# A graph network of four edge stages: the norm's factors by a power on GpSimd, and the third convolution in three staged parts

**Trace summary.** How to read it: one execution, slowest core, us unless ns; L and a number is a source line. 1 busy time by engine, 2 the same in 40 slices (tenths; PEclk the granted TensorE clock), 3 DMA queues, 4 the chain that set the end, 5 groups by cost and what they waited for, 6 DMA issues and landing times. The chain is left out here.

```text
span 8607.4 us, 146704 instructions
## 1 busy us (share of the span) xinstructions
PE 5549.2 (64%) x35290; PEld 5027.7 (58%) x35290; DVE 6335.9 (74%) x28321; ACT 3996.4 (46%) x10871; POOL 2390.6 (28%) x3234
## 2 busy tenths in 40 slices
PE   3777777777444467776661355588787787766665
PEld 3666666666333356666661354577776777756665
DVE  5999999999666656666768778777776777755555
ACT  3777777777555544444441111233333333333333
POOL 3555543333445411111110000112121121133333
PEclk9888888888666667777775566699998898987887
DMA  2222221111344421111110233323332333222222
GB/s 58 66 63 61 61 62 62 63 61 63 79 99 108 105 56 49 43 49 43 50 42 16 66 88 90 79 72 70 72 72 67 72 72 73 65 64 63 68 67 57
DMA packets 1108388, 567.68 MB, mean 66 GB/s; under 512 B 458057, under 2 KB 1097923, under 8 KB 1108210
## 3 DMA queue, kind: packets, MB, share of 16 engines
q1 hardware_dynamic: 1009912, 492.65, 23.0%
q0 software_dynamic: 71200, 57.71, 3.1%
q10 hardware_dynamic: 27200, 16.49, 0.6%
HBM read 375.39 MB, written 236.76 MB: 71 GB/s over the span
## 5 line engine op out<-in xcount | busy, mean ns | idle before, releaser
L1877 POOL DMA_INDIRECT l_xs<-D,l_slot x600 | 601.5, 1002 | 2726.0 <-DMA l_attr<-attr 2566.5
L1014 PE MATMUL nodes_b_y<-w_sc_m,nodes_tm 128*128 128x128 f32 x2352 | 589.6, 335 | 405.7 <-ACT nodes_tm L929 401.4
L1014 PEld LDWEIGHTS nodes_b_y<-w_sc_m,nodes_tm 128*128 128x128 f32 x2352 | 386.3, 206 | 556.5 <-ACT nodes_tm L929 556.3
L929 ACT ACTIVATE nodes_tm<-nodes_b_t 128x384 f32<-128x384 f32 x1176 | 520.3, 486 | 295.0 <-PE nodes_b_t L1007 281.5
L796 DVE BATCH_NORM_STATS2 nodes_st<-nodes_pre 128x6 f32<-128x160 f32 x2352 | 591.0, 314 | 63.0
L641 POOL TENSOR_SCALAR nodes_z<-nodes_xin,nodes_entry 128x64 f32<-128x64 f32 x784 | 352.6, 450 | 1005.5 <-DVE nodes_entry L801 1005.5
L1142 POOL DMA_INDIRECT att_xr<-in_xa,att_eint x200 | 207.2, 1036 | 1281.9 <-DMA att_attr<-attr 1229.6
L923 ACT ACTIVATE nodes_z<-nodes_pre,nodes_mv 128x160 f32<-128x160 f32 x1568 | 540.4, 425 | 0.0
L842 DVE SCALAR_TENSOR_TENSOR nodes_pre<-nodes_b_y,nodes_ac,nodes_z 128x160 f32<-128x160 f32 x1568 | 489.1, 371 | 41.7 <-PE nodes_b_y L1016 28.7
L1003 PE MATMUL nodes_b_t<-w_ident,nodes_z 128*128 128x128 f32 x1176 | 356.6, 303 | 214.3 <-POOL nodes_z L642 213.0
L1015 PE MATMUL nodes_b_y<-w_sc_b_m,nodes_tm 128*128 128x128 f32 x2352 | 486.4, 291 | 0.0
(11 more groups left out here) (360 smaller groups left out, 20126.9 us busy)
## 6 DMA issues: line engine op xcount, KB each, us to landing
nodes_xin<-in_xa SPq DMA_DIRECT2D x392, 161.0 KB
out_x<-nodes_ob SPq DMA_DIRECT2D x392, 160.0 KB, 1.8
l_xd<-D SPq DMA_DIRECT2D x300, 163.0 KB, 3.1
B<-sources_x SPq DMA_DIRECT2D x300, 160.0 KB, 3.0
l_xs<-B SPq DMA_DIRECT2D x300, 160.0 KB
l_row<-dst_row SPq DMA_DIRECT2D x300, 128.5 KB
D<-l_xo SPq DMA_DIRECT2D x200, 163.0 KB, 2.7
D<-upd_x SPq DMA_DIRECT2D x100, 163.0 KB, 4.4
```

The costliest lines, as they stand in the source:

```text
L929: act.activation(tm[b][:, :], b_t[s][:, 0:3 * P], ACT.Copy).then_inc(turned_out[b], 1)
L1014: pe.matmul(yy[:, 0:P], tm[b][:, 0:P], wm[0][:, :], start=True, stop=True)
L1877: pool.indirect_dma_start(xs[b][:, k, :], None, d[f"D{l}"], bass.IndirectOffsetOnAxis(ap=meta[b][:, k, M_REP:M_REP + 1].bitcast(I32), axis=0),
```

**Timings so far.**

- time, median of 3 runs: 8587.82 us (8577.94 to 8600.88)
- the profiled execution: its own time, its span: 8609.07 us, 8607.4 us
- busy share of the span: TensorE, VectorE, ScalarE, GpSimd: 64%, 74%, 46%, 28%
- mean granted clock of TensorE, share of full speed: 0.791
- `conv3`, from one first scan (L2357, at 8115.86 us) to the next (at 8156.91 us): 41.05 us

**Task.**

```python
def _layernorm(x, axis=-1, eps=1e-05):
    m = jnp.mean(x, axis=axis, keepdims=True)
    v = jnp.var(x, axis=axis, keepdims=True)
    return (x - m) / jnp.sqrt(v + eps)
# layer 0, ahead of the attention: scalars s (64), vectors v (32 x 3)
s_n = (s - mu) * jax.lax.rsqrt(var + EPS) * gamma_s + beta_s
rms = jnp.sqrt(jnp.mean(jnp.sum(v * v, axis=-1), axis=-1, keepdims=True) + EPS)
v_n = v / rms[..., None] * gamma_v[None, :, None]
# the layers
x = _layernorm(x + _L0_gnn_ref(x, ...))
x = _layernorm(x + _L1_gnn_ref(x, ...))
x = _layernorm(x + _L2_gnn_ref(x, ...))
x = _layernorm(x + _L3_gnn_ref(x, ...))
```

**Patch.** The attention stage, the update and the convolutions get their factors from GpSimd, which raises variance plus epsilon to the power -0.5. The square on ScalarE takes the mean's scale along. `Norm` works on two places at a time. In `conv3` TensorE is ordered by `staged` too, the `xd` loads wait only for the sum of the iteration before, and the scatter's indices are loaded from GpSimd's own queue.

```diff
 # attend0
+                def inverses(i):                     # GpSimd, after the gathers of iteration i
+                    for b in range(PLACES):
+                        free(pool, xn_s[b], i)
+                        free(pool, xn_v[b], i)
+                        apart(pool, aggr[b], i + 1, passed)
+                    pool.tensor_scalar(ves[:, 0, :, :], mvs[:, :, :, 1], EPS, None, ALU.add).then_inc(ve_done, 1)
+                    for b in range(PLACES):
+                        apart(pool, squares[b], i + 1, passed)
+                    pool.tensor_scalar(ves[:, 1, :, :], sss[:, :, :], EPS, None, ALU.add).then_inc(ve_done, 1)
+                    apart(pool, ve_done, 2 * i + 2, passed)
+                    for r in range(2):
+                        pool.tensor_tensor(rss[:, r, :, :], ves[:, r, :, :], w["half"][:, :, :], ALU.pow).then_inc(scl, 1)
-                def inverses(i):                     # VectorE
-                    dve.wait_ge(roots, i + 1)
-                    dve.reciprocal(rss[:, :, :, :], sds[:, :, :, :]).then_inc(scl, 1)
-                def deviations(i):                   # ScalarE, between values(i - 1) and last_products(i - 1)
-                    act.activation(sds[:, 1, :, :], sss[:, :, :], ACT.Sqrt, bias=w["eps"][:, 0:1], scale=1.0 / CV)
-                    act.activation(sds[:, 0, :, :], mvs[:, :, :, 1], ACT.Sqrt, bias=w["eps"][:, 0:1]).then_inc(roots, 1)
 # Norm, in update0, conv and conv3
-        for b in range(PLACES):
-            dve.wait_ge(self.roots[b], n)
-            dve.reciprocal(self.rs[b][:, :], self.sd[b][:, :]).then_inc(self.scl[b], 1)
-        for b in range(PLACES):
-            dve.wait_ge(self.scl[b], n)
-            dve.scalar_tensor_tensor(self.nb[b][:, :], self.mv[b][:, :, 0], -1.0, self.rs[b][:, :],
-                                     ALU.mult, ALU.mult).then_inc(self.nbd[b], 1)
-    def scalar_roots(self, act, n, eps):
-        for b in range(PLACES):
-            act.wait_ge(self.aggr[b], n)
-            act.activation(self.sd[b][:, :], self.mv[b][:, :, 1], ACT.Sqrt, bias=eps).then_inc(self.roots[b], 1)
+    def pool_factors(self, pool, i, applied, half):
+        for a in range(2):
+            bs = slice(2 * a, 2 * a + 2)
+            for b in (2 * a, 2 * a + 1):
+                free(pool, applied[b], i)
+                apart(pool, self.aggr[b], i + 1, self.passed)
+            pool.tensor_scalar(self.ve[:, bs, :], self.mv[:, bs, :, 1], EPS, None, ALU.add)
+            pool.tensor_scalar(self.nm[:, bs, :], self.mv[:, bs, :, 0], -1.0, None, ALU.mult).then_inc(self.scl[a], 1)
+            apart(pool, self.scl[a], 2 * i + 1, self.passed)
+            pool.tensor_tensor(self.rs[:, bs, :], self.ve[:, bs, :], half[:, bs, :], ALU.pow).then_inc(self.scl[a], 1)
+            apart(pool, self.scl[a], 2 * i + 2, self.passed)
+            pool.tensor_tensor(self.nb[:, bs, :], self.nm[:, bs, :], self.rs[:, bs, :], ALU.mult).then_inc(self.nbd[a], 1)
 # conv3: SyncE
-                        free(sp, stored[b], 32 * i)
                         free(sp, pre_done[b], i)
-                        sp.dma_start(last[b][:, :, :], tiles_of(d["meta"], at, K)).then_inc(xd_in[b], 16)
 # conv3: GpSimd
                 def scatters(i):
+                    for b in range(PLACES):
+                        free(pool, stored[b], 32 * i)
+                        pool.dma_start(last[b][:, :, :], tiles_of(d["meta"], pos(i, b), K)).then_inc(last_in[b], 16)
...
                 gathers(0)
-                with pool.Fori(1, iters) as i:
+                gathers(1)
+                norm.pool_factors(pool, 0, xo_done, w["half"][:, :, 0:PAIR])
+                scatters(0)
+                with pool.Fori(2, iters) as i:
                     gathers(i)
+                    norm.pool_factors(pool, i - 1, xo_done, w["half"][:, :, 0:PAIR])
                     scatters(i - 1)
 # conv3: TensorE, body(i) cut into sources, messages and update
-                body(0)
-                with pe.Fori(1, iters) as i:
-                    body(i)
+                staged(pe, iters, sources, update, messages)
```

More of the change, by code:

```diff
@@ L472, in load_weights @@
     eps = tile("eps", [P, 5])
+    half = tile("half", [P, PLACES, 2 * PAIR])
     big = [w[n] for n in w if n.endswith("_m") or n.endswith("_r")]
@@ L515, in _ @@
                 dve.memset(slots[:, :], d["E_pad"] + 1).then_inc(slots_set, 1)
+                dve.memset(half[:, :, :], -0.5)
                 dve.memset(eps[:, 0:1], EPS)
@@ L1048, in attend0 @@
         mvs, sss = A.sb("mv", [P, PLACES, 2 * K, 2]), A.sb("ss", [P, PLACES, 2 * K])
-        sds, rss = A.sb("sd", [P, 2, PLACES, 2 * K]), A.sb("rs", [P, 2, PLACES, 2 * K])
+        rss, ves = A.sb("rs", [P, 2, PLACES, 2 * K]), A.sb("ve", [P, 2, PLACES, 2 * K])
         xn = A.sbs("xn", [P, K, XN])
@@ L1077, in attend0 @@
         stats, squares, aggr = (A.sems(n) for n in ("stats", "squares", "aggr"))
-        roots, scl = A.sem("roots"), A.sem("scl")
+        scl, ve_done = A.sem("scl"), A.sem("ve_done")
         xn_s, xn_v, turned, turned_out = (A.sems(n) for n in ("xn_s", "xn_v", "turned", "turned_out"))
@@ L1145, in body @@
                                 bounds_check=top, oob_is_err=False).then_inc(d_in[b], 16)
+                    inverses(i)
                 body(0)
@@ L1174, in statistics, with normalise @@
                         ins.then_inc(aggr[b], 1)
-                def inverses(i):
-                    dve.wait_ge(roots, i + 1)
-                    dve.reciprocal(rss[:, :, :, :], sds[:, :, :, :]).then_inc(scl, 1)
-                    dve.wait_ge(scl, i + 1)
-                def normalise(b):
+                def normalise(i, b):
+                    dve.wait_ge(scl, 2 * i + 2)
                     for k in range(2 * K):
@@ L1291, in body @@
                         if more and b in (1, 2):
[L1292 to L1295, removed]
+                            normalise(i + 1, 2 * b - 2)
+                            normalise(i + 1, 2 * b - 1)
                     dve.wait_ge(h_ready[-1], i + 1)
                 statistics(0)
-                inverses(0)
                 for b in range(PLACES):
-                    normalise(b)
+                    normalise(0, b)
                 body(0)
@@ L1315, in squared @@
                     for k in range(2 * K):
-                        ins = act.activation(sq[b][:, k, :], xr[b][:, k, CS:C], ACT.Square, accum_out=sss[:, b, k:k + 1])
+                        ins = act.activation(sq[b][:, k, :], xr[b][:, k, CS:C], ACT.Square, scale=float(CV) ** -0.5,
+                                             accum_out=sss[:, b, k:k + 1])
                     ins.then_inc(squares[b], 1)
-                def deviations(i):
-                    n = i + 1
-                    for b in range(PLACES):
-                        act.wait_ge(squares[b], n)
-                        act.wait_ge(aggr[b], n)
-                    act.activation(sds[:, 1, :, :], sss[:, :, :], ACT.Sqrt, bias=w["eps"][:, 0:1], scale=1.0 / CV)
-                    act.activation(sds[:, 0, :, :], mvs[:, :, :, 1], ACT.Sqrt, bias=w["eps"][:, 0:1]).then_inc(roots, 1)
                 def normalise(i, b):
-                    act.wait_ge(scl, i + 1)
+                    act.wait_ge(scl, 2 * i + 2)
                     for k in range(2 * K):
@@ L1376, in body @@
                     values(i)
-                    if more:
-                        deviations(i + 1)
                     for b in range(PLACES):
@@ L1386, in _ @@
                     squared(0, b)
-                deviations(0)
                 for b in range(PLACES):
@@ L1613, in __init__, with vector @@
         K = PAIR
[L1614 to L1617, removed]
+        self.st = A.sbs("n_st", [P, K, 6])
+        self.mv = A.sb("n_mv", [P, PLACES, K, 2])
+        self.rs, self.nb, self.ve, self.nm = (A.sb(f"n_{n}", [P, PLACES, K]) for n in ("rs", "nb", "ve", "nm"))
+        self.stats, self.aggr = A.sems("n_stats"), A.sems("n_aggr")
+        self.scl, self.nbd = A.sems("n_scl", 2), A.sems("n_nbd", 2)
         self.passed = A.sem("n_passed")
-    def vector(self, dve, n, pre, pre_ready):
+    def vector(self, dve, i, pre, pre_ready):
         for b in range(PLACES):
-            dve.wait_ge(pre_ready[b], n)
+            dve.wait_ge(pre_ready[b], i + 1)
             for k in range(PAIR):
@@ L1639, in scalar_roots @@
-    def scalar_roots(self, act, n, eps):
-        for b in range(PLACES):
-            act.wait_ge(self.aggr[b], n)
-            act.activation(self.sd[b][:, :], self.mv[b][:, :, 1], ACT.Sqrt, bias=eps).then_inc(self.roots[b], 1)
+            if b % 2:
+                free(dve, self.nbd[b // 2], i)
+                for o in (b - 1, b):
+                    apart(dve, self.stats[o], i + 1, self.passed)
+                    for k in range(PAIR):
+                        ins = dve.bn_aggr(self.mv[:, o, k, :], self.st[o][:, k, :])
+                    ins.then_inc(self.aggr[o], 1)
@@ L1644, in scalar_apply @@
```

(63 more changed lines are left out.)

2 lines of the change are left out of this document (removed).

**Effect.** Change in run time: +0.46%.

The changed kernel takes 8640.75 us (median of 4 runs, 8631.88 to 8652.83), the kernel before 8591.90 us (8577.94 to 8600.88): a ratio of 1.0046, with a 95% interval of 1.0032 to 1.0060. It is 49 us slower. Forecast were 8486 us.

What follows compares the result with a forecast made beforehand. No single engine was taken to bound the edge stages, each a loop of engines waiting for one another. Attention -35, update -27, convolutions 1 and 2 -15, convolution 3 -25: -102 us, from 8588 to 8486 us, range 8390 to 8585.

Steps and rivals of the forecast that it cites:

- two stages forecast to gain: Convolutions 1 and 2, forecast at -15 us, and convolution 3, forecast at about -25 us.
- The size of the factors: GpSimd's factors: 1.5 us in convolution 3's ring; in convolutions 1 and 2, 0.3 us gained over the roots.
- The paths: Convolutions 1 and 2: norm, apply, weight copies, VectorE; convolution 3: a new ring of 39 to 40 us.
- Convolutions 1 and 2: Along norm, apply, weight copies, VectorE, GpSimd's early first half gains 0.3 us in 50 iterations: -15 us.
- Convolution 3: Its loop of 41.0 us loses the transposes' waits but becomes a ring of 39 to 40 us: about -25 us.
- the ring: Convolution 3: gathers, sources, update, factors, metadata loads and scatters wait for one another, 39 to 40 us.
- The attention: Without ScalarE's roots ahead of its last products, VectorE's wait shrinks about 1.4 us in 25 iterations: -35 us.
- The update: VectorE, carrying this loop, loses four reciprocals and four products, about 1.1 us an iteration: -27 us.
- The rival that was named: Power 2 us or more, update at lower clock; convolution 3 45 us an iteration; near 8680 us; slower overall 0.13.

**Why the prediction was wrong: two stages forecast to gain lose, because GpSimd's factors take 4.4 us on a path.**

The main cause is this. The norm's factors took GpSimd about 4.4 us an iteration (two halves of 2.2 us, one after the other) where 1.5 us were forecast; in the convolutions that chain stands on the path. With the change in convolutions 1 and 2 alone the kernel was 0.61% slower, with the one in convolution 3 alone 0.44% slower, and with the ones in the attention and update alone 0.44% faster; the whole change is 0.46% slower.

**The size of the factors (wrong, and the step that failed).** The forecast's sum for convolution 3 has the factors at 1.5 us, and for convolutions 1 and 2 it has them a little quicker than the roots, both without any row of a power. A power over 128x4 took 1046 ns, the two additions and products 198 to 233 ns each, and each dependence 0.18 us: 2.2 us for a half, and the second half starts only when the first is done. The paths were named rightly; the term for the factors on them was too small by 2.9 us.

**Convolutions 1 and 2 (wrong in sign).** The path was named rightly: norm, apply (ScalarE scales and shifts the rows), weight copies (ScalarE copies the next places' weights), VectorE, which multiplies by them. Gained were to be 0.3 us; lost were 1.03 us an iteration. From the first statistics to the first use of the weights it was 7.20 us before (6021.08 to 6028.28) and is 8.23 us (6023.19 to 6031.42). The apply, the copies and VectorE's first use, in the timelines of ScalarE and VectorE before:
```profile
6024.40 3.40 ACT L1645 ACTIVATE l_xo<-l_pre,l_n_nb,l_n_rs 128x160 f32<-128x160 f32 x8 [0.38 <-DVE l_n_nb L1636]
6027.70 0.84 ACT L2081 ACTIVATE l_we<-l_bank 128x384 f32<-128x384 f32 x2
6028.28 0.42 DVE L2004 TENSOR_TENSOR l_p<-l_we,l_bank 128x256 f32<-128x256 f32 x1 [3.49 <-ACT l_we L2081]
```
And after the change, where both halves hold up the copies:
```profile
6027.06 1.75 ACT L1650 ACTIVATE l_xo<-l_pre,l_n_nb,l_n_rs 128x160 f32<-128x160 f32 x4 [15.89 <-POOL l_n_nb L1647]
6029.19 1.75 ACT L1650 ACTIVATE l_xo<-l_pre,l_n_nb,l_n_rs 128x160 f32<-128x160 f32 x4 [0.38 <-POOL l_n_nb L1647]
6030.85 0.84 ACT L2095 ACTIVATE l_we<-l_bank 128x384 f32<-128x384 f32 x2
6031.42 0.42 DVE L2018 TENSOR_TENSOR l_p<-l_we,l_bank 128x256 f32<-128x256 f32 x1 [5.27 <-ACT l_we L2095]
```
With every power in these two stages made twice the kernel lost another 0.84%, about 72 us. With the weight copies put ahead of the apply (and the loads of the rows to add ahead of the stores), that wait of VectorE, 251.5 us in the two stages, fell to nothing, and they took 1720.4 us in place of 1986.5 us.

**Convolution 3 (the ring rightly seen, its length not).** A ring of gathers, sources, update, factors, index loads and scatters was forecast at 39 to 40 us, and it is one: 43.1 us. Term by term, forecast and measured: gathers and scatters 20.8 and 20.9 us, landing and sources 2.6 and 3.7, update 7 and 7.9, addition and statistics 3 and 2.0, factors 1.5 and 4.4, index loads 4 and 4.2. The factors are the largest miss, 2.9 of 4.2 us; with them at 1.5 us the same terms give 40.2 us (an estimate), less than the 41.0 us that most iterations took before. On the mean of the stage the loss is smaller than 43.1 less 41.0, from 41.7 to 43.0 us an iteration: four iterations of the kernel before took 45 to 47 us, with the update at a granted clock of 0.50 to 0.54. Moving only the index loads out of the ring gave 39.7 us. Doing the gathers ahead of the scatters as well opened the ring: 30.7 us, and with convolutions 1 and 2 as before the kernel was 3.7% faster than before.

**Factors and new order together.** With GpSimd's factors alone in convolution 3 the kernel was faster than before (ratio 0.9921), and so it was with TensorE's new order, the earlier loads and ScalarE's roots (0.9951). Together they lose (1.0044), because the new order makes GpSimd's queue the ring, and the factors and the loads behind them are put into that queue.

**The attention (size right, mechanism wrong).** Forecast were 35 us, from ScalarE's roots holding up its last products; 38 us came (28 us in a run with attention and update changed alone; over six traces with each form of the stage, 1465.9 to 1472.0 us and 1427.8 to 1445.3 us, the mean gain is 32 us), but that wait did not shrink: that the size agrees is luck. Waits of VectorE in the attention, before and after (line, what it waited for: us in total, times, longest):
```profile
DVE att_h L1262 <- ACT att_e L1365: 149.0, 25, 6.3
...
DVE att_h L1262 <- issue: 27.9, 23, 1.2
```
```profile
DVE att_h L1276 <- ACT att_e L1369: 147.8, 24, 6.3
```
The products that ScalarE waits for come from TensorE, and their group was misread: its rows of two instructions each are half a place, so the first place ended at 3644.6 us, when ScalarE reached it, and not 1.4 us earlier. What went from VectorE is the second row, 27.9 us, and the 25 reciprocals of 0.315 us, 36 us together. ScalarE's normalisation no longer waits for VectorE's reciprocal, 156.6 us in total before and 7.4 us now for GpSimd's factors, but that wait moved rather than went: ScalarE's wait ahead of its last products rose from 21.2 to 155.1 us. That the second row and the reciprocals are the gain is read from these waits, and no run takes them apart.

**The update (right, but smaller).** 18 us came in place of 27. Reciprocals and products are gone, but by their starts they held VectorE for 0.91 us and not 1.1 us (6023.49 to 6024.40 us in convolution 1, where the same lines run), and with the aggregation cut into pairs of places the statistics last 2.60 us in place of 2.41 us (6023.19 to 6025.79 us, and 6021.08 to 6023.49 us before). That leaves 0.72 us in each of 25 iterations, 18 us.

**The rival that was named** joined a power of 2 us or more to an update at TensorE's lower clock, with 1 us lost in each of 50 iterations of convolutions 1 and 2. That last part came, 1.03 us, with two powers of 1.05 us one behind the other. The lower clock did not carry the loss in convolution 3: the stretch of the update shown above had a granted clock of 0.88, and one update of the 25 ran at 0.50. The clock does matter in this order, though: with TensorE's new order and the roots kept, some iterations had the update at 0.50 (1.2 GHz) and lasted 45 us, others at 1.00 (2.4 GHz) and 37.2 us.

On the table loads, the Trainium skill ("ScalarE: Activation LUTs", What ACT_TABLE_LOAD costs) gives about 1283 ns for the load and 1380 ns of drain with it. The load took 1283 ns here, but no drain of that length shows on either side of it: in the attention stage the activation ahead of the load ended at 3642.72 us, the load ran for 1.28 us from 3642.74 us, and the root began at 3644.03 us. The measurement decides here: the switch cost about 1.3 us. The Trainium skill's advice in "GPSIMD Engine Reference", Engine selection, is to give elementwise work to VectorE rather than GpSimd. The rows agree in direction: the same subtraction over 128x96 took GpSimd 567 ns and VectorE 320 ns in the kernel before.

**What to carry to other kernels.**

When work moves to an idle engine, ask not how idle that engine is but what stands behind the new work in its queue, and in the queue of whoever waits for it; the same factors gained 0.8% in one order of convolution 3 and lost in another. Lay out a stage's ring term by term, then look for a term that need not be in it: with the index loads and the gathers moved ahead an iteration of convolution 3 fell from 43.1 to 30.7 us, and after that the choice of engine for the factors was worth 0.4 us. An operation with no row in the trace deserves a price range, not a point.

**What the runs showed of the hardware that was not expected.**

- A power on GpSimd takes 1046 ns over 128x4 and 2914 ns over 128x16, an estimate of 156 ns for each further element of a partition ((2914 - 1046) / 12), while an addition takes 233 ns over 128x4 and 253 to 332 ns over 128x16.
- A plain load issued by GpSimd occupies it for 0.72 to 0.78 us (13 KB), an indirect one for about 1.0 us with 0.30 us before the next.
- With the same code, iterations of convolution 3 ran the same update in 14.2 us at a granted clock of 0.50 or in 7.8 us at 1.00. In both, TensorE had taken the sources place by place as the gathers landed; what decided between them is left open.
